# Reading an expert's down weights and bias where they lie, at a register's offset

## The chip, the cores and the metric

The kernel runs on one core of one Trainium2 chip, in one launch. What is measured is the device time of that core in microseconds (us). The core has five engines with instruction streams of their own: TensorE (PE in the profile, PEld for its weight loads), VectorE (DVE), ScalarE (ACT), GpSimd (POOL) and SyncE (SP, which here only issues DMAs). A q behind an engine's name (PEldq, ACTq) means the sequencer of that engine: its register instructions, waits and loads of a register.

## What is computed

A small audio tower: 16 sequences of 249 patches become tokens of 128 channels, a two-layer selective scan runs over them, and a mixture of experts closes it. The change touches only the last part. Cut to it:

```python
def moe(xf, Wr, br, W1, b1, W2, b2):            # xf: 3984 tokens x 128
    probs = softmax(xf @ Wr + br)               # 8 experts
    vals, idx = top_k(probs, 2)
    cw = (one_hot(idx, 8) * vals[..., None]).sum(axis=1)
    out = 0
    for e in range(8):
        h = relu(xf @ W1[e] + b1[e])            # 128 -> 512
        y = h @ W2[e] + b2[e]                   # 512 -> 128
        out = out + cw[:, e:e+1] * y
    return out
h = h + moe(layernorm(h), ...)
```

All of it is float32.

## The kernel before

The span has three stages. Until about 552 us the scan runs, tile by tile (a tile is two sequences), and the tokens of the finished tiles are routed: GpSimd scatters each token's row, with an indirect DMA (`scatter`, L434), into a queue in HBM that has a region for each expert. From about 552 to 723 us 70 blocks of 128 queued rows are worked off. From there to the end the results are read back, weighted and added (L1134 on VectorE, L490 on GpSimd).

The stage of the 70 blocks is the one that the change touches. Block m has 128 rows, all of one expert. Which expert it is stands in `table[0, 1, m]` in SBUF, since it depends on the data. The weights of all experts lie in SBUF from the start, in `moe_all`: `up_all` holds 8 times 516 columns (512 of the up weights, 4 of the bias), `down_all` 8 times 640 (512 of the down weights, 128 of the bias `b2`, the same in all partitions). What each engine does for block m:

- SP (`load`, L373 to L379) reads the queue row from the table into a register and fetches the block into `xg`, four buffers deep.
- TensorE (`turn`, L1388) runs three groups in a row: `up` of block m (L1367, four float32 matmuls of 128 x 128, each in two records of the profile, so 8), `turn_x`, a transpose of block m+1 (L1361), and `down` of block m-1 (L1376, again four matmuls and 8 records). Before `up` it waits for ScalarE's copies `up_copied` and `xT_ready`, before `down` for both halves of the relu (`relu_a`, `relu_v`) and for `down_copied`.
- ScalarE (`turn`) reads the expert of block m+1 into a register (L728), copies its up weights into one of two buffers `up_w` (L733), copies the transposed rows out of PSUM (L718), and does two of the four relus (L723).
- VectorE (`turn`, in its own block) does the other two relus (L1057), then `finish` of block m-1 (L1065: PSUM plus bias, into one of two buffers `ysb`), then reads the expert of block m+1 into a register (`expert_of`, L1069), copies the block's list of result rows (`goes`, L1052) and then that expert's 640 columns of down weights and bias into one of two buffers `down_w` (`copy_down`, L1048), on which `down` and a later `finish` work. In blocks 0 to 19 it also does pieces of the routing of the last tile and of the second half of the table (`beside`).
- GpSimd (`store_rows`) copies the list of result rows into `goes_now` (L463), waits for `y_ready`, and writes `ysb` to HBM with an indirect DMA (L468). `ysb[b]` is free for a new `finish` when the store of two blocks earlier has landed (`stored[b]`). In its `Fori` loop, from block 26 on, there is a tiny instruction on `held` (L467) ahead of each store. After the stores of blocks 10, 12, ... 24 comes one of the last tile's 8 scatters (L434).

The order on each engine is the order of the code. Blocks 8 to 67 run in `Fori` loops on TensorE, 20 to 67 on VectorE, 26 to 69 on GpSimd; the others are written out. The buffers `up_w`, `down_w` and `hid` lie in `hc_all`; `xT` and `ysb` in `hT`.

The whole of the copy and of its use:

```python
def copy_down(e, b):
    nc.vector.tensor_copy(down_w[b][:], down_all[:, bass.ds(e, 1), :]...).then_inc(down_copied, 1)
# TensorE
pe.wait_ge(down_copied, m + 1)
ins = nc.tensor.matmul(bank(4 + b, 128), hid[b][:, f, :], down_w[b][:, 128 * f:128 * (f + 1)], ...)
# VectorE, in finish
nc.vector.tensor_tensor(ysb[b][:], bank(4 + b, 128), down_w[b][:, HIDDEN:DOWN], ALU.add)
```

Of the kernel before, what the change touches and what calls it, by code (L numbers as in the profile page):

```python
# [7 lines left out]
EXPERTS, HIDDEN, TOP = 8, 512, 2  # L8
# [12 lines left out]
FCH = HIDDEN // 128  # L21
# [11 lines left out]
UP, DOWN = HIDDEN + FCH, HIDDEN + CHANNELS  # L33


def audio_tower(nc, x_rows, w_tok, pos, a_cols, w_dt, w_b, w_c, w_lin, w_dec, vecs, w_r, b_r, w_up, w_down,
# [7 lines left out]
    with ExitStack() as ctx:  # L44
# [3 lines left out]
        def sem(name):  # L48
            return ctx.enter_context(nc.semaphore(name))
# [26 lines left out]
        down_all = moe_all[:, EXPERTS * UP:].rearrange("p (e n) -> p e n", e=EXPERTS)  # L76
# [22 lines left out]
        hc_all = sb("hc_all", [128, 8 * TOK])  # L99
# [42 lines left out]
        def lay(store, at, n, parts=128):  # L142
            return [store[0:parts, at + b * n:at + (b + 1) * n] for b in range(2)]
# [1 line left out]
        xT = lay(hT, 0, 128)  # L145
        ysb = lay(hT, 256, CHANNELS)
        up_w = lay(hc_all, 0, UP)
        down_w = lay(hc_all, 2 * UP, DOWN)
        hid = [v.rearrange("p (f m) -> p f m", f=FCH) for v in lay(hc_all, 2 * (UP + DOWN), FCH * 128)]

        yb = moe_all[0:CHUNK, 0:TILES * TOP * CHUNKS * CHANNELS].rearrange("p (t j k d) -> p t j k d", t=TILES, j=TOP, k=CHUNKS)

# [2 lines left out]
        def bank(k, n=TOK, p=128):  # L155
            return psum[0:p, k * BANK:k * BANK + n]
# [46 lines left out]
        t_step, t_cols, t_rows, t_ready = (sem(n) for n in ("t_step", "t_cols", "t_rows", "t_ready"))  # L203
        xg_in = [sem(f"xg_in{b}") for b in range(4)]
        goes_set = sem("goes_set")
        turned, xT_ready, goes_ready, up_copied, down_copied = (sem(n) for n in ("turned", "xT_ready", "goes_ready", "up_copied", "down_copied"))
        up_done, relu_a, relu_v, down_done, y_ready = (sem(n) for n in ("up_done", "relu_a", "relu_v", "down_done", "y_ready"))
        stored = [sem(f"stored{b}") for b in range(2)]
        yb_in = [sem(f"yb_in{t}") for t in range(TILES)]
# [46 lines left out]
        def early(x, n):  # L256
            return isinstance(x, int) and x < n
# [525 lines left out]
        def _(dve):  # L783
# [260 lines left out]
            dve.wait_ge(moe_in, 32)  # L1044
            dve.wait_ge(t_ready, 1)

            def copy_down(e, b):
                nc.vector.tensor_copy(down_w[b][:], down_all[:, bass.ds(e, 1), :].rearrange("p e n -> p (e n)")).then_inc(down_copied, 1)  # L1048

            def copy_goes(m, q, nth):  # L1050
                dve.wait_ge(xg_in[q], 16 * nth)
                nc.vector.tensor_copy(goes[:, bass.ds(m, 1)], xg[q][:, CHANNELS:ROW].bitcast(i32)).then_inc(goes_ready, 1)  # L1052
# [6 lines left out]
                ins.then_inc(relu_v, 1)  # L1059

            def finish(b, n, before_):
                dve.wait_ge(down_done, n)
                if before_ is not None:
                    dve.wait_ge(stored[b], 16 * before_)
                nc.vector.tensor_tensor(ysb[b][:], bank(4 + b, 128), down_w[b][:, HIDDEN:DOWN],  # L1065
                                        ALU.add).then_inc(y_ready, 1)

            def expert_of(m):
                return dve.value_load(table[0:1, 1, bass.ds(m, 1)], min_val=0, max_val=EXPERTS - 1)  # L1069

            def turn(m, q, nth, done_before, is_last=False):

                b, o = q % 2, 1 - q % 2
                relus(b, m + 1)
                if done_before is not None:
                    finish(o, m, None if early(done_before, 1) else done_before)
                if not is_last:
                    e = expert_of(m + 1)
                    copy_goes(m + 1, (q + 1) % 4, nth)
                    if not early(m, 1):  # L1080
                        dve.wait_ge(y_ready, m)
                    copy_down(e, o)

            copy_down(expert_of(0), 0)
            route_norm(TILES - 1, k=3)
            copy_goes(0, 0, 1)
            for n in range(3):
# [52 lines left out]
        def _(pe):  # L1140
# [228 lines left out]
                ins.then_inc(up_done, 1)  # L1369

            def down(b, m):
                pe.wait_ge(relu_a, m + 1)
                pe.wait_ge(relu_v, m + 1)
                pe.wait_ge(down_copied, m + 1)
                for f in range(FCH):
                    ins = nc.tensor.matmul(bank(4 + b, 128), hid[b][:, f, :],  # L1376
                                           down_w[b][:, 128 * f:128 * (f + 1)], start=(f == 0), stop=(f == FCH - 1))
                ins.then_inc(down_done, 1)

            pe.wait_ge(r_filled, TILES - 1)  # L1380
# [91 lines left out]
```

## Time and profile before

| | us |
|---|---|
| median of 3 runs | 754.8 |
| lowest, highest | 753.24, 757.56 |
| the profiled execution | 753.3 |
| its span, first to last instruction | 751.5 |
| TensorE busy in the span | 545.1 (73%) |
| VectorE busy | 626.4 (83%) |
| ScalarE busy | 405.6 (54%) |
| GpSimd busy | 470.5 (63%) |

The profile is of one execution: 1.8 us of its 753.3 lie outside the span. The shares are means over stages with different limits: VectorE's 83% comes from the scan, where it is busy in nine tenths of every slice. The chain of waits, which is followed back from the last instruction, runs through TensorE's `up` and `down` for most of the 70 blocks. TensorE's busy time there has to be read with care, since the ends of matmuls are modelled and its records overlap. GpSimd's time between instructions counts as idle even where it prepares the next DMA.

### The profile page before, as it was taken

What the parts mean: (1) busy time and instruction counts of PE and PEld (TensorE: products, weight loads), DVE (VectorE), ACT (ScalarE), POOL (GpSimd) and SP (SyncE); (2) the same over time, 40 slices, a digit from 0 to 9 for tenths busy, and PEclk for the clock granted to TensorE, in tenths of its full rate; (3) what the DMA queues carried; (4) which work ended last, traced back from release to release, by engine and by line L of the source; (5) the groups of instructions that cost most, each with busy time, mean ns of one, the idle gap of its engine ahead of it and who ended that gap; (6) DMA issues with size and microseconds to landing.
All of it is one profiled execution on the core that took longest, in us unless ns stands there. A gap on an engine that the chain in (4) does not pass through costs nothing. (4 is left out here: it accounts for less than half of the span.)

```text
span 751.5 us, 12063 instructions
## 1 busy us (share of the span) xinstructions
PE 545.1 (73%) x2590; PEld 287.1 (38%) x2590; DVE 626.4 (83%) x1245; ACT 405.6 (54%) x818; POOL 470.5 (63%) x394
## 2 busy tenths in 40 slices
PE   3576766776877778777777777757569977999920
PEld 1121222223223223223222322213249867999920
DVE  2189999999999999999999999598837754777748
ACT  1454665675566666666666555443346644666610
POOL 0036556565588578668758857666845566777753
PEclk9965986998998798798699788756769999999965
DMA  9679377667475585756846748184012222221235
GB/s 252 202 191 218 105 181 181 165 172 190 118 198 149 151 210 138 182 150 153 206 121 186 188 127 201 52 209 101 19 43 61 68 67 67 66 64 57 63 130 211
DMA packets 70624, 105.38 MB, mean 140 GB/s; under 512 B 13849, under 2 KB 64926, under 8 KB 70336
## 3 DMA queue, kind: packets, MB, share of 16 engines
q1 hardware_dynamic: 60672, 91.53, 47.2%
q0 software_dynamic: 7616, 9.31, 4.5%
q10 hardware_dynamic: 2304, 4.20, 1.5%
q8 instruction: 10, 0.16, 0.1%
q14 instruction: 22, 0.18, 0.1%
HBM read 81.28 MB, written 15.98 MB: 129 GB/s over the span
## 5 line engine op out<-in xcount | busy, mean ns | idle before, releaser
L445 POOL TENSOR_TENSOR hc_all<-state_all,C 128x996 f32<-128x996 f32 x128 | 280.8, 2194 | 187.6 <-DVE state_all L945 159.1
L945 DVE TENSOR_TENSOR_SCAN state_all<-decay,psum 128x498 f32<-128x498 f32 x256 | 300.1, 1174 | 0.0
L1297 PE MATMUL psum<-S_dx,spreadr 128*128 128x498 f32 x256 | 160.8, 638 | 98.8 <-DVE state_all L945 91.7
L650 ACT ACTIVATE decay<-spreadt,acol 128x496 f32<-128x496 f32 x256 | 177.6, 705 | 74.0 <-DVE state_all L945 68.3
L924 DVE TENSOR_TENSOR psum<-psum,B 128x498 f32<-128x498 f32 x256 | 168.2, 662 | 18.9 <-PE psum L1297 18.2
L1297 PEld LDWEIGHTS psum<-S_dx,spreadr 128*128 128x128 f32 x256 | 55.9, 220 | 256.5 <-DVE state_all L945 199.5
L468 POOL DMA_INDIRECT results<-hT,goes_now x70 | 70.4, 1006 | 44.9 <-issue 22.3
L434 POOL DMA_INDIRECT queue<-staged,seats x64 | 83.3, 1302 | 23.9 <-issue 14.5
L1213 PE MATMUL psum<-hc_all,gath 128*32 128x498 f32 x512 | 85.6, 750 | 9.8 <-POOL hc_all L445 9.8
L1376 PE MATMUL psum<-hc_all 128*128 128x128 f32 x560 | 77.9, 283 | 11.9 <-DVE hc_all L1057 11.3
L1367 PE MATMUL psum<-hT,hc_all 128*128 128x128 f32 x560 | 78.6, 285 | 0.7 <-ACT hT L718 0.7
L1376 PEld LDWEIGHTS psum<-hc_all 128*128 128x128 f32 x560 | 69.6, 195 | 15.4 <-issue 14.3
L733 ACT COPY hc_all<-moe_all 128x516 f32 x70 | 43.5, 622 | 54.8 <-DVE hc_all L1057 52.6
L1367 PEld LDWEIGHTS psum<-hT,hc_all 128*128 128x128 f32 x560 | 70.7, 197 | 2.0 <-issue 1.0
L723 ACT ACTIVATE hc_all<-psum,hc_all 128x128 f32<-128x128 f32 x140 | 44.2, 371 | 0.7 <-PE psum L1367 0.7
L1057 DVE TENSOR_SCALAR hc_all<-psum,hc_all 128x128 f32<-128x128 f32 x140 | 42.1, 342 | 0.5 <-PE psum L1367 0.4
L1065 DVE TENSOR_TENSOR hT<-psum,hc_all 128x128 f32<-128x128 f32 x70 | 19.9, 285 | 21.3 <-DMA results<-hT,goes_now 15.7
L1048 DVE COPY hc_all<-moe_all 128x640 f32 x70 | 35.6, 509 | 1.9 <-issue 1.1
L1052 DVE COPY goes<-xg 128x1 int32 (+1 forms) x70 | 10.7, 153 | 31.7 <-issue 31.4
L1172 PE MATMUL psum<-Y,wdt 128*128 128x498 f32 x32 | 27.5, 958 | 12.8 <-DVE Y L809 11.8
L538 ACT CAST dx_hi<-dx 128x498 fp32r<-128x498 f32 x16 | 9.7, 608 | 36.8 <-DVE dx L821 36.8
L1213 PEld LDWEIGHTS psum<-hc_all,gath 128*32 128x32 f32 x512 | 11.5, 123 | 42.6 <-POOL hc_all L445 24.6
(169 smaller groups left out, 635.1 us busy)
## 6 DMA issues: line engine op xcount, KB each, us to landing
spreadt<-steps SPq DMA_DIRECT2D x256, 249.0 KB, 4.1
xg<-queue SPq DMA_DIRECT2D x70, 64.5 KB, 1.9
steps<-dt SPq DMA_DIRECT2D x16, 249.0 KB, 2.7
S_dx<-dx_hi SPq DMA_DIRECT2D x32, 124.5 KB, 3.8
S_dx<-dx_lo SPq DMA_DIRECT2D x32, 124.5 KB, 2.2
moe_all<-w_down SPq DMA_DIRECT2D x1, 2560.0 KB, 15.2
moe_all<-w_up SPq DMA_DIRECT2D x1, 2064.0 KB, 9.1
moe_all<-results SPq DMA_DIRECT2D x8, 256.0 KB, 6.8
```

The source lines that it names most:

```text
L434: nc.gpsimd.indirect_dma_start(out=queue, out_offset=bass.IndirectOffsetOnAxis(ap=seats[0:n, j, k:k + 1], axis=0), in_=staged[0:n, j, k, : ...
L445: nc.gpsimd.tensor_tensor(hc_all[:, (i % 8) * TOK:(i % 8 + 2) * TOK].rearrange("p (g n) -> p g n", g=2), state_all[:, i % 4:i % 4 + 2, :], ...
L468: nc.gpsimd.indirect_dma_start(out=results, out_offset=bass.IndirectOffsetOnAxis(ap=goes_now[b][:], axis=0), in_=ysb[b][:], in_offset=None ...
L650: nc.scalar.activation(decay[i % 4][:, :, 1:LENGTH], spreadt[i % AHEAD][:, :, 1:LENGTH], ACT.Exp, scale=acol[:, layer, group(i):group(i) + ...
L723: ins = nc.scalar.activation(hid[b][:, f, :], up_out(b, f), ACT.Relu, bias=up_w[b][:, HIDDEN + f:HIDDEN + f + 1])
L733: nc.scalar.copy(up_w[b][:], up_all[:, bass.ds(e, 1), :].rearrange("p e n -> p (e n)")).then_inc(up_copied, 1)
L924: nc.vector.tensor_tensor(bank(DX + i % 4), bank(DX + i % 4), B[par][:], ALU.mult).then_inc(b_done, 1)
L945: nc.vector.tensor_tensor_scan(state[i % 4], decay[i % 4][:].rearrange("p b t -> p (b t)"), bank(DX + i % 4), 0.0, ALU.mult, ALU.add).then ...
L1213: ins = nc.tensor.matmul(psum[32 * quad:32 * quad + 32, NSUM * BANK:NSUM * BANK + TOK], gath[:, group(i) % 4, :], hc[i % 8][:], start=Fals ...
L1297: nc.tensor.matmul(bank(DX + i % 4), spreadr[:, g % 8, :], S_dx[par][:, g // 8, :], start=True, stop=True).then_inc(rep_dx, 1)
L1367: ins = nc.tensor.matmul(up_out(b, f), up_w[b][:, 128 * f:128 * (f + 1)], xT[b][:], start=True, stop=True)
L1376: ins = nc.tensor.matmul(bank(4 + b, 128), hid[b][:, f, :], down_w[b][:, 128 * f:128 * (f + 1)], start=(f == 0), stop=(f == FCH - 1))
```

## The change

VectorE's `copy_down` is gone, with its 70 copies of 640 columns, the semaphore `down_copied`, the two buffers `down_w`, and the wait for `y_ready` ahead of each copy. `hid` moves to the place of `down_w` in `hc_all`. TensorE's `down` reads the expert of its block from the table into a register of its own, before it waits for the relus, and its four matmuls take their moving operand from `down_all` at that register's offset. VectorE's `finish` takes the bias from `down_all` in the same way, and its read of the expert's number moves from behind `finish` to its start: it now reads the number of the block that it finishes.

```diff
-        down_w = lay(hc_all, 2 * UP, DOWN)
-        hid = [v.rearrange("p (f m) -> p f m", f=FCH) for v in lay(hc_all, 2 * (UP + DOWN), FCH * 128)]
+        hid = [v.rearrange("p (f m) -> p f m", f=FCH) for v in lay(hc_all, 2 * UP, FCH * 128)]
...
-            def copy_down(e, b):
-                nc.vector.tensor_copy(down_w[b][:], down_all[:, bass.ds(e, 1), :].rearrange("p e n -> p (e n)")).then_inc(down_copied, 1)
-
...
             def finish(b, n, before_):
+                e = expert_of(n - 1)
                 dve.wait_ge(down_done, n)
                 if before_ is not None:
                     dve.wait_ge(stored[b], 16 * before_)
-                nc.vector.tensor_tensor(ysb[b][:], bank(4 + b, 128), down_w[b][:, HIDDEN:DOWN],
+                nc.vector.tensor_tensor(ysb[b][:], bank(4 + b, 128),
+                                        down_all[:, bass.ds(e, 1), HIDDEN:DOWN].rearrange("p e n -> p (e n)"),
                                         ALU.add).then_inc(y_ready, 1)
...
                 if not is_last:
-                    e = expert_of(m + 1)
                     copy_goes(m + 1, (q + 1) % 4, nth)
-                    if not early(m, 1):
-                        dve.wait_ge(y_ready, m)
-                    copy_down(e, o)
-
-            copy_down(expert_of(0), 0)
+
...
             def down(b, m):
+                e = pe.value_load(table[0:1, 1, m:m + 1] if isinstance(m, int) else table[0:1, 1, bass.ds(m, 1)],
+                                  min_val=0, max_val=EXPERTS - 1)
                 pe.wait_ge(relu_a, m + 1)
                 pe.wait_ge(relu_v, m + 1)
-                pe.wait_ge(down_copied, m + 1)
                 for f in range(FCH):
                     ins = nc.tensor.matmul(bank(4 + b, 128), hid[b][:, f, :],
-                                           down_w[b][:, 128 * f:128 * (f + 1)], start=(f == 0), stop=(f == FCH - 1))
+                                           down_all[:, bass.ds(e, 1), 128 * f:128 * (f + 1)].rearrange("p e n -> p (e n)"),
+                                           start=(f == 0), stop=(f == FCH - 1))
                 ins.then_inc(down_done, 1)
```

TensorE, one block in its last `Fori` loop, before. `ISA` and `REGISTER_ALU` are register instructions of the sequencer.

```order
L1367 MATMUL psum<-hT,hc_all 128x128 [waits up_copied,xT_ready]
L1367 MATMUL psum<-hT,hc_all 128x128 x3
L1360 ISA
L1361 MATMUL psum<-ident,xg 128x128 [waits xg_in1]
L1376 MATMUL psum<-hc_all 128x128 [waits down_copied,relu_v,relu_a]
L1376 MATMUL psum<-hc_all 128x128 x3
L1364 REGISTER_ALU
```

The same block in the changed kernel (its line numbers are lower by 5 or 6: L1361 is `up`, L1355 `turn_x`, L1366 the read of the expert, L1371 `down`). `TENSOR_LOAD` reads the word of the table into a register.

```order
L1361 MATMUL psum<-hT,hc_all 128x128 [waits up_copied,xT_ready]
L1361 MATMUL psum<-hT,hc_all 128x128 x3
L1354 ISA
L1355 MATMUL psum<-ident,xg 128x128 [waits xg_in1]
L1366 ISA
L1366 TENSOR_LOAD table
L1366 ISA x2
L1371 ISA [waits relu_v,relu_a]
L1371 MATMUL psum<-moe_all,hc_all 128x128
L1371 ISA
```

Between the transpose and `down` stand four new rows of the sequencer, and each of the four matmuls of `down` has a register instruction of its own ahead of it, of which the first now carries the wait for the relus.

VectorE, one block in its `Fori` loop, before: relus, `finish`, the read of the expert, `goes`, the copy.

```order
L1057 TENSOR_SCALAR hc_all<-psum,hc_all 128x128 [waits up_done]
L1057 TENSOR_SCALAR hc_all<-psum,hc_all 128x128
L1064 ISA [waits down_done]
L1065 TENSOR_TENSOR hT<-psum,hc_all 128x128 [waits stored1]
L1069 ISA
L1069 TENSOR_LOAD table
L1069 ISA x2
L1051 ISA
L1052 ISA [waits xg_in1]
L1052 COPY goes<-xg 128x1
L1048 ISA [waits y_ready]
L1048 COPY hc_all<-moe_all 128x640
```

And in the changed kernel (L1053 the relus, L1067 the read, L1062 `finish`, L1048 now `goes`):

```order
L1053 TENSOR_SCALAR hc_all<-psum,hc_all 128x128 [waits up_done]
L1053 TENSOR_SCALAR hc_all<-psum,hc_all 128x128
L1067 ISA
L1067 TENSOR_LOAD table
L1067 ISA x2
L1061 ISA [waits down_done]
L1062 ISA [waits stored1]
L1062 TENSOR_TENSOR hT<-psum,moe_all 128x128
L1047 ISA
L1048 ISA [waits xg_in1]
L1048 COPY goes<-xg 128x1
```

The read stands ahead of `finish` instead of behind it, `finish` has one register instruction more, and the copy with its wait has left the end of the block. The instructions of ScalarE, GpSimd and SP are as they were.

## Rows read from the trace of the kernel before

**Rows 1.** Busy time by stage: engine busy us (records), then clock, DMA, GB/s.
```profile
590.00:640.00 50.00, 38.18 (x305) 35.94 (x305) 28.31 (x107) 23.50 (x71) 33.30 (x46) 0.97 0.26 68
640.00:715.00 75.00, 74.90 (x646) 73.67 (x645) 52.37 (x188) 49.80 (x152) 53.61 (x114) 1.00 0.21 62
```

**Rows 2.** Timeline of POOL's stores, blocks 28 and 68: start, duration, line, idle before.
```profile
640.80 0.99 POOL L468 DMA_INDIRECT results<-hT,goes_now  x1 [0.51 <-DMA results<-hT,goes_now]
...
719.95 0.99 POOL L468 DMA_INDIRECT results<-hT,goes_now  x1 [0.52 <-issue]
```

**Rows 3.** Timeline of DVE, one block in the even stretch.
```profile
662.39 0.60 DVE L1057 TENSOR_SCALAR hc_all<-psum,hc_all 128x128 f32<-128x128 f32 x2
662.91 0.28 DVE L1065 TENSOR_TENSOR hT<-psum,hc_all 128x128 f32<-128x128 f32 x1
663.73 0.15 DVE L1052 COPY goes<-xg 128x1 int32 x1 [0.54 <-issue]
663.89 0.50 DVE L1048 COPY hc_all<-moe_all 128x640 f32 x1
```

**Rows 4.** Groups on POOL, 588 to 641 us (three), then 641 to 718 (two).
```profile
L468 POOL DMA_INDIRECT results<-hT,goes_now x20 | 20.6, 1032 | 16.2 <-POOL goes_now L463 6.2 <-DVE goes L1052 4.7 <-issue 3.1
L434 POOL DMA_INDIRECT queue<-staged,seats x8 | 10.4, 1295 | 2.4 <-issue 1.2 <-DVE hT L1065 0.6 <-DVE goes L1052 0.6
L463 POOL COPY goes_now<-goes 128x1 int32<-128x1 int32 (+1 forms) x19 | 4.4, 233 | 0.2
...
L468 POOL DMA_INDIRECT results<-hT,goes_now x40 | 39.8, 994 | 18.7 <-issue 18.2 <-DMA results<-hT,goes_now 0.5
...
L463 POOL COPY goes_now<-goes 128x1 int32 x39 | 7.6, 194 | 0.3
```

**Rows 5.** L434 by itself (min, median, max ns); timeline of POOL and DVE.
```profile
L434 POOL DMA_INDIRECT queue<-staged,seats x8: 1208/1280/1487, 591.0 to 631.7; - x8
...
605.35 0.35 POOL L463 COPY goes_now<-goes 128x1 int32<-128x1 int32 x1
...
604.89 0.77 DVE L1048 COPY hc_all<-moe_all 128x640 f32 x1
```

**Rows 6.** Timeline of PE, DVE and POOL, blocks 6 to 10.
```profile
579.64 1.06 PE L1367 MATMUL psum<-hT,hc_all 128*128 128x128 f32 x8
580.64 1.06 PE L1376 MATMUL psum<-hc_all 128*128 128x128 f32 x8
581.54 1.06 PE L1367 MATMUL psum<-hT,hc_all 128*128 128x128 f32 x8
...
582.49 0.28 DVE L1065 TENSOR_TENSOR hT<-psum,hc_all 128x128 f32<-128x128 f32 x1
...
580.97 1.04 POOL L468 DMA_INDIRECT results<-hT,goes_now  x1 [1.01 <-DVE goes L1052]
583.61 0.98 POOL L468 DMA_INDIRECT results<-hT,goes_now  x1 [1.40 <-DVE goes L1052]
...
589.70 1.04 POOL L468 DMA_INDIRECT results<-hT,goes_now  x1 [0.98 <-DVE hT L1065]
```

**Rows 7.** Sequencer work by line (min, median, max ns); then PE's timeline in the scan.
```profile
L728 ACTq FUSED_REGOPS  x97: 46/152/158, 562.9 to 713.5; - x97
L728 ACTq TENSOR_LOAD <-table x68: 273/278/693, 562.6 to 712.9; - x68
...
L1374 PEldq EVENT_SEMAPHORE  x70: 51/523/1417, 562.1 to 717.7; - x70
...
L1198 PEldq FUSED_REGOPS  x4: 56/56/56, 208.0 to 392.7; - x4
...
208.08 1.07 PE L1197 MATMUL psum<-lin,wdec 128*128 128x498 f32 x2
208.98 1.00 PE L1198 MATMUL psum<-hT,ident 128*128 x2
```

**Rows 8.** Timeline of POOL, the store of block 23.
```profile
628.47 1.00 POOL L468 DMA_INDIRECT results<-hT,goes_now  x1 [2.02 <-issue]
```

More of the change, by code:

```diff
@@ L205, in audio_tower @@
         goes_set = sem("goes_set")
-        turned, xT_ready, goes_ready, up_copied, down_copied = (sem(n) for n in ("turned", "xT_ready", "goes_ready", "up_copied", "down_copied"))
+        turned, xT_ready, goes_ready, up_copied = (sem(n) for n in ("turned", "xT_ready", "goes_ready", "up_copied"))
         up_done, relu_a, relu_v, down_done, y_ready = (sem(n) for n in ("up_done", "relu_a", "relu_v", "down_done", "y_ready"))
@@ L1064, in finish @@
                     dve.wait_ge(stored[b], 16 * before_)
-                nc.vector.tensor_tensor(ysb[b][:], bank(4 + b, 128), down_w[b][:, HIDDEN:DOWN],
+                nc.vector.tensor_tensor(ysb[b][:], bank(4 + b, 128),
+                                        down_all[:, bass.ds(e, 1), HIDDEN:DOWN].rearrange("p e n -> p (e n)"),
                                         ALU.add).then_inc(y_ready, 1)
             def expert_of(m):
-                return dve.value_load(table[0:1, 1, bass.ds(m, 1)], min_val=0, max_val=EXPERTS - 1)
+                return dve.value_load(table[0:1, 1, m:m + 1] if isinstance(m, int) else table[0:1, 1, bass.ds(m, 1)],
+                                      min_val=0, max_val=EXPERTS - 1)
             def turn(m, q, nth, done_before, is_last=False):
@@ L1371, in down @@
             def down(b, m):
+                e = pe.value_load(table[0:1, 1, m:m + 1] if isinstance(m, int) else table[0:1, 1, bass.ds(m, 1)],
+                                  min_val=0, max_val=EXPERTS - 1)
                 pe.wait_ge(relu_a, m + 1)
                 pe.wait_ge(relu_v, m + 1)
-                pe.wait_ge(down_copied, m + 1)
                 for f in range(FCH):
                     ins = nc.tensor.matmul(bank(4 + b, 128), hid[b][:, f, :],
-                                           down_w[b][:, 128 * f:128 * (f + 1)], start=(f == 0), stop=(f == FCH - 1))
+                                           down_all[:, bass.ds(e, 1), 128 * f:128 * (f + 1)].rearrange("p e n -> p (e n)"),
+                                           start=(f == 0), stop=(f == FCH - 1))
                 ins.then_inc(down_done, 1)
```

## The prediction, made before the changed kernel ran

> **What bounds the kernel now.** I read the table of busy time by stage first, since the change touches only the 70 blocks. From 640 to 715 us [rows 1] TensorE looks like the bound, with 74.90 of 75 us busy. That is where a reader can go wrong: the ends of its records are modelled, and it is busy to the rim also when it is held back a little in each block. So I looked for what keeps the beat. The timeline of GpSimd [rows 2] shows the store of block 28 at 640.80 and that of block 68 at 719.95: 79.15 us over 40 blocks, 1.979 each. The group of these stores [rows 4] has 18.2 us of idle time with "issue" as its end, and 0.5 us behind a DMA: GpSimd waits there for nobody. It is self-paced, by 0.994 for the store, 0.194 for `goes_now`, the small instruction on `held`, and the preparation of the next store. TensorE's own floor is read where nothing holds it: two `up` groups start at 579.64 and 581.54 [rows 6], 1.90 apart. So GpSimd is the bound there by 0.08 us a block, and TensorE is next.
>
> VectorE is third. Its block [rows 3] is relus at 662.39, `finish` at 662.91, 0.54 us idle with nothing to wait for (the read of the expert's number), `goes` at 663.73, the copy at 663.89 for 0.50. Its beat is GpSimd's, through the landing of the store of two blocks earlier. Taking 0.5 us from an engine that is held back by another gives nothing by itself.
>
> From 590 to 640 us [rows 1] no engine but GpSimd is near its limit: 33.30 of 50 us busy, and that leaves out the fixed preparation ahead of each store (the 0.77 us in [rows 6]). It carries the eight scatters of the last tile there, and it is the bound again.
>
> **The change, part by part.**
>
> *The 70 copies on VectorE.* 0.50 us each [rows 3]. From block 28 on they go at no gain, because GpSimd's beat covers them. With that cover gone (a faster GpSimd) TensorE would be late next, after 0.08 us a block, 3 us over 40 blocks.
>
> *What the copies do to GpSimd.* This is where I expect the gain. In [rows 5] a `goes_now` copy on GpSimd, normally 0.19, takes 0.35 while VectorE's copy lies beside it, which itself takes 0.77 instead of 0.50. One of the two holds up the other. In the even stretch these meetings fall on `held` and are absorbed: the beat stays 1.979. Between 588 and 641 us they fall on the path. I take the excess from the group means [rows 4]: stores 1032 against 994 ns, 20 of them, 0.76 us; scatters 1295 against the shortest of 1208 [rows 5], 8 of them, 0.70; `goes_now` 233 against 194, 19 of them, 0.74. Together 2.20 us, and all of it on GpSimd's chain. Bounds: nothing of it, if the excess has another cause, and 2.2. I take 2.2, since the row with both engines long at once is near to a proof.
>
> By the Trainium skill (SBUF — State Buffer, "SBUF: two separate sides") a VectorE copy in a two-port mode and GpSimd exclude each other for a whole instruction, and descriptors of GpSimd's DMAs cannot be written meanwhile; the rows above agree. By that rule none of the remaining VectorE work of the loop (PSUM sources, one input from SBUF) would hold GpSimd.
>
> *The first blocks.* Up to block 10 stores often wait for `finish`. Block 7 shows a late VectorE: `down` ends at 580.64 + 1.06 = 581.70, `finish` starts at 582.49 behind copy, routing and relus, and the store starts at 583.61 [rows 6]. Without the copy (and with 0.79 us to win) `finish` could follow `down`, and the store is then set by GpSimd: 580.97 + 1.04 + 0.19 + 0.77 = 582.97, 0.64 earlier. The store of block 10 shows 0.98 of idle time where 0.77 is the fixed part, another 0.21 that may or may not go. Between 0 and 0.85; I take 0.7, by the nearer row.
>
> *The moved read on VectorE.* The same number of reads. It now runs beside the relus (0.60 us) instead of behind `finish`. In the trace everything between the start of `finish` and that of `goes` is 663.73 - 662.91 = 0.82, which bounds the read from above. So a `finish` that follows the relus at once may start up to 0.3 us later than now; one that waits for a landing or for `down` doesn't care. `store_rows` needs `y_ready` only when GpSimd comes to it, and in the even stretch it never waits for it. Nothing.
>
> *The new read on TensorE.* No register is loaded on TensorE in this trace, so I bound it. The nearest rows are ScalarE's [rows 7]: 278 ns for the load in the median, 46 and 152 for the register instructions around it, some 0.5 us, or with VectorE's 0.82 as the upper end, 0.5 to 0.8 us a block. It is in TensorE's queue behind `up` and the transpose, ahead of the wait for the relus. What hides it is the work that the array already has in hand: from the first `up` record to the first `down` record it has 580.64 - 579.64 = 1.00 us [rows 6]. That the sequencer does run ahead is shown by L1374, the wait ahead of `down` [rows 7]: it shows 523 ns in the median for all 70 blocks, and that is time in which the sequencer stood and the array worked on. The load takes the place of a wait. On VectorE and ScalarE the load doesn't wait for the engine to empty either: with it inside, [rows 3] have only 0.54 us of idle time. So I take nothing. If the cover were absent the cost would be 0.5 to 0.8, less 0.08 of slack, in each of some 60 blocks: 25 to 43 us. What is queued behind the load is `down`, and behind that the next `up`; VectorE's `finish`, and so the stores, wait for them.
>
> The Trainium skill gives the load a floor of about 600 ns (DMA: Bandwidth & Descriptors, "Latency and other measured facts"). [rows 7] show 273 at the least, so the rule is not met on ScalarE. With 600 in place of 278 the read would be some 0.8 us, still inside 1.00.
>
> *The register instruction ahead of each matmul of `down`.* The scan has the same form: the matmul at L1198 takes its moving operand at a register's offset, its register instruction takes 56 ns, and it starts at 208.98, before the modelled end of L1197 (208.08 + 1.07) [rows 7]. A matmul of `down` has 1.06 / 4, some 0.25 us, to cover 56 ns. Nothing; at the worst four times 56 ns a block, 0.22, less the slack of 0.08: 0.14 times 60 blocks, 8 us.
>
> *The dropped waits* (`down_copied`, `y_ready`) are met before the relus' in the even stretch. Nothing. After the last store the reading back and the sums are the same.
>
> **The sum.** 0.76 + 0.70 + 0.74 + 0.7 = 2.9 us, from the profiled execution's 753.3 to 750.4 (span 751.5 to 748.6). That execution is 1.5 us under the median of the three runs, 754.8; on the median the forecast is 754.8 - 2.9 = 751.9.
>
> **The rivals.**
>
> *TensorE becomes the bound (slower).* Its slack is 0.08 us a block, and every block gets a load and eight or so sequencer instructions. It decides from 0.08 us of uncovered time on. For it: the narrow slack, and that no load on TensorE is in the trace. Against it: the idle 523 ns of the sequencer at L1374 and the matmul at L1198. Its mild form, the register instructions uncovered, costs 8 us and gives 754.8 - 2.9 + 8 = 760. Its full form, the load uncovered, costs 25 to 43 us and gives 777 to 795.
>
> *GpSimd's excess stays (no change).* The long instructions between 588 and 641 us could come from DMA traffic of the same stretch, with the scatters as the only new thing in it. Against it stands the pair in [rows 5], and that the excess is spread over copies and DMAs alike. Only the first blocks' 0.7 us would go: 754.1.
>
> *More than the sum (faster).* The store of block 23 has 2.02 us of idle time ahead of it instead of 0.77 [rows 8], right behind a scatter that met a VectorE copy. If that is a late effect of the meeting, 1.25 us more go: 754.8 - 4.15 = 750.6. I don't take it, since one row in 70 has it and nothing in the rows names its cause.
>
> **How the numbers follow.** The forecast has 0.54, with a range of its own from 750.8 to 753.6 (half of the 2.2, or 1.1 more than the sum). More than the sum 0.17, the excess stays 0.14, TensorE's mild form 0.10, its full form 0.05. A measurement of this kernel tells about 0.5%, 3.8 us, from no change. Faster by more than that means under 751.0: the 0.17, and 0.08 from the forecast's lower end, 0.25. Slower means over 758.6: 0.13 (most of TensorE's two forms). The rest is 0.62. For 8 in 10 the range goes from 749.5, under the larger gain, to 758.0, which leaves out the slower forms (0.13 or so) and the rim below (0.05).
>
> **What would show it.** In the profile after: GpSimd's beat from block 28 on still 1.98 us; stores, scatters and `goes_now` between 588 and 641 us at 994, 1208 and 194 ns in the mean; the store of block 7 within 2.0 us of that of block 6. On TensorE: `up` to `up` at the latest every 1.98 us, and the first record of `down` no more than 0.11 us behind the transpose. VectorE's busy time falls by some 35 us with nearly nothing on the clock. The prediction is wrong if the beat after block 28 is another one: over 1.98 would be TensorE's register work, under it would mean that GpSimd was not self-paced.

## The result, and the profile after

| | before | after |
|---|---|---|
| median, us (20 runs each, in turn on the same chips) | 755.0 | 753.0 |
| lowest, highest | 752.54, 757.89 | 749.54, 755.26 |
| profiled execution, time and span | 753.3, 751.5 | 753.1, 751.2 |

The ratio is 0.9968, with a 95% interval of 0.9956 to 0.9980: 2.4 us less, between 1.5 and 3.3. The interval leaves out 1, so the kernel is faster, if by less than the 0.5% that the prediction took for what a measurement can tell. The median is 1.1 us from the forecast's 751.9. The two spans differ by only 0.3 us, because in this execution the scan itself ran later: GpSimd's last product of the scan starts at 537.96 before and at 540.04 after, and nothing in that stage was changed. So I compare the stage of the blocks by itself, from there on.

In the table the starts of GpSimd's stores cut that stage; each column is the difference of two starts in its timeline. The experiments stand in it too, each told further down.

```
us                      scan end  stores  stores  stores   stores  last    whole
                        to store 0  0-10   10-28   28-68   68-69   store   stage
                                                                   to end
before                    29.41    22.32   51.10   79.15    2.71   28.80   213.50
after                     29.73    21.77   49.53   79.34    1.98   28.85   211.19
e1 idle copy              29.75    22.32   50.05   84.69    1.98   28.79   217.57
e2 idle copy from 10      29.72    22.02   50.35   84.77    1.98   28.81   217.64
e3 idle reduce from 10    29.67    22.17   49.51   79.20    1.98   28.74   211.27
e4 two reads, TensorE     29.70    24.51   49.36   95.81    1.98   29.03   230.39
e5 three reads, TensorE   28.41    29.99   57.47  123.50    2.57   28.91   270.85
e8 TensorE's half alone   29.43    22.38   50.90   79.10    1.98   28.81   212.59
e6 after, goes_now moved  29.69    21.23   41.36   76.41    1.96   28.89   199.55
e7 before, goes_now moved 29.41    22.57   43.71   76.13    1.81   28.79   202.41
e9 e6, read moved first   29.71    22.45   41.36   76.48    1.82   28.73   200.54
```

The stage is 2.3 us shorter: 1.57 between the stores of blocks 10 and 28, where the last tile's scatters are, 0.55 before them, 0.73 at the very end, and 0.5 given back, 0.32 ahead of store 0 and 0.19 in the even stretch.

The groups on GpSimd from 590 to 642 us, after, answer to [rows 4] (two us later, as the stage began two us later):

```profile
L467 POOL DMA_INDIRECT results<-hT,goes_now x20 | 19.9, 993 | 16.3 <-POOL goes_now L462 8.5 <-DVE goes L1048 4.2 <-issue 3.6
L433 POOL DMA_INDIRECT queue<-staged,seats x8 | 10.2, 1276 | 2.4 <-issue 2.1 <-DVE goes L1048 0.3
L462 POOL COPY goes_now<-goes 128x1 int32<-128x1 int32 (+1 forms) x19 | 3.7, 194 | 0.2
```

Stores and `goes_now` have come down to what they cost in the even stretch: 1032 to 993 and 233 to 194 ns. The scatters hardly moved, 1295 to 1276. The excess that went is 20 x 0.039 + 19 x 0.039 + 8 x 0.019 = 0.78 + 0.74 + 0.15 = 1.67 us, against the 1.57 that the stretch lost.

The even stretch after, in GpSimd's timeline (blocks 28 and 68), then in the groups of VectorE and of GpSimd from 641 to 718 us:

```profile
641.06 0.99 POOL L467 DMA_INDIRECT results<-hT,goes_now  x1 [0.51 <-issue]
...
720.40 0.99 POOL L467 DMA_INDIRECT results<-hT,goes_now  x1 [0.52 <-issue]
```

```profile
L1053 DVE TENSOR_SCALAR hc_all<-psum,hc_all 128x128 f32<-128x128 f32 x78 | 23.6, 344 | 2.2 <-issue 2.2
L1062 DVE TENSOR_TENSOR hT<-psum,moe_all 128x128 f32<-128x128 f32 x39 | 11.4, 292 | 39.3 <-DMA results<-hT,goes_now 39.3
```

```profile
L467 POOL DMA_INDIRECT results<-hT,goes_now x39 | 38.7, 993 | 20.2 <-issue 20.2
```

The beat is (720.40 - 641.06) / 40 = 1.984, as in [rows 2]. VectorE has 0.5 us a block to spare and spends it waiting: `finish` now stands idle for 39.3 us, all of it until a store has landed. VectorE's busy time over the span fell from 626.4 to 591.8 us, and GpSimd's stores wait for nobody, as before. By stage (columns as in [rows 1]):

```profile
590.00:640.00 50.00, 40.67 (x324) 37.69 (x323) 19.12 (x93) 25.39 (x75) 32.38 (x47) 0.97 0.28 70
640.00:715.00 75.00, 74.96 (x650) 72.83 (x649) 34.14 (x149) 51.99 (x154) 51.93 (x115) 1.00 0.23 62
```

TensorE's new sequencer work, by line (min, median, max ns), and its records of one block:

```profile
L1366 PEldq FUSED_REGOPS  x130: 46/151/165, 564.9 to 717.3; - x130
L1366 PEldq TENSOR_LOAD <-table x70: 297/303/981, 564.3 to 717.0; - x70
L1366 PEldq SEQ_ASSERT  x70: 18/18/28, 565.1 to 717.5; - x70
...
L1371 PEldq FUSED_REGOPS  x280: 46/46/65, 565.3 to 718.1; - x140
```

```profile
661.76 1.06 PE L1361 MATMUL psum<-hT,hc_all 128*128 128x128 f32 x8
662.65 0.27 PE L1355 MATMUL psum<-ident,xg 128*128 128x128 f32 x1
662.76 1.06 PE L1371 MATMUL psum<-moe_all,hc_all 128*128 x8
663.65 1.06 PE L1361 MATMUL psum<-hT,hc_all 128*128 128x128 f32 x8
```

The load takes 303 ns in the median, and the register instruction ahead of a matmul 46. `down` starts 0.11 us behind the transpose, one record's distance: the read leaves no hole in the array's work.

Two stores beside those of [rows 6] and one beside [rows 8], in GpSimd's timeline:

```profile
583.41 0.98 POOL L467 DMA_INDIRECT results<-hT,goes_now  x1 [1.09 <-DVE goes L1048]
...
585.36 0.98 POOL L467 DMA_INDIRECT results<-hT,goes_now  x1 [0.77 <-POOL goes_now L462]
...
629.35 1.01 POOL L467 DMA_INDIRECT results<-hT,goes_now  x1 [2.02 <-issue]
```

Block 7's store follows block 6's after 1.95 us, where it was 2.64. The gap ahead of block 23's store is 2.02 us, unchanged.

### The profile page after: what moved, and what is told of

Its sections match the earlier page's. It is cut to its first block and busy times, and to the rows that moved or that the text cites. A ratio compares the mean times of both kernels' runs of the same rounds, so it can differ in the third digit from the quotient of the medians.

```text
span 751.2 us, 12544 instructions
## 1 busy us (share of the span) xinstructions
PE 548.5 (73%) x2590; PEld 286.1 (38%) x2591; DVE 591.8 (79%) x1175; ACT 407.2 (54%) x818; POOL 466.4 (62%) x394
## 5 line engine op out<-in xcount | busy, mean ns | idle before, releaser
L1291 PE MATMUL psum<-S_dx,spreadr 128*128 128x498 f32 x256 | 162.6, 648 | 97.6 <-DVE state_all L944 90.8
L1207 PE MATMUL psum<-hc_all,gath 128*32 128x498 f32 x512 | 88.8, 777 | 9.8 <-POOL hc_all L444 9.7
L1371 PE MATMUL psum<-moe_all,hc_all 128*128 x560 | 78.7, 285 | 10.1 <-DVE hc_all L1053 9.1
L1062 DVE TENSOR_TENSOR hT<-psum,moe_all 128x128 f32<-128x128 f32 x70 | 20.4, 292 | 78.1 <-DMA results<-hT,goes_now 69.5
L1361 PE MATMUL psum<-hT,hc_all 128*128 128x128 f32 x560 | 76.9, 282 | 0.7 <-ACT hT L717 0.7
L1371 PEld LDWEIGHTS psum<-moe_all,hc_all 128*128 128x128 f32 x560 | 69.6, 195 | 15.3 <-issue 14.2
L1361 PEld LDWEIGHTS psum<-hT,hc_all 128*128 128x128 f32 x560 | 70.6, 198 | 2.1 <-issue 1.0
L1053 DVE TENSOR_SCALAR hc_all<-psum,hc_all 128x128 f32<-128x128 f32 x140 | 42.3, 344 | 7.4 <-PE psum L1361 4.3
L1224 PE MATMUL psum<-wr,xn 128*128 128x8 f32 x64 | 16.0, 377 | 14.2 <-DVE xn L839 14.2
L717 ACT COPY hT<-psum 128x128 f32<-128x128 f32 x70 | 18.4, 263 | 12.6 <-PE psum L1355 12.1
```

Of the source, the lines that this page charges most:

```text
L1207: ins = nc.tensor.matmul(psum[32 * quad:32 * quad + 32, NSUM * BANK:NSUM * BANK + TOK], gath[:, group(i) % 4, :], hc[i % 8][:], start=Fals ...
L1291: nc.tensor.matmul(bank(DX + i % 4), spreadr[:, g % 8, :], S_dx[par][:, g // 8, :], start=True, stop=True).then_inc(rep_dx, 1)
L1361: ins = nc.tensor.matmul(up_out(b, f), up_w[b][:, 128 * f:128 * (f + 1)], xT[b][:], start=True, stop=True)
```

## The experiments

**Is it the copy, and where it stands?** e1 puts an idle copy of the same 640 columns back on VectorE, into a buffer that nobody reads, right behind `goes`; e2 does it from block 10 on.

```diff
                 if not is_last:
                     copy_goes(m + 1, (q + 1) % 4, nth)
+                    nc.vector.tensor_copy(idle[o][:], down_all[:, 0:1, :].rearrange("p e n -> p (e n)"))
```

> The changed kernel, and in each block VectorE makes a copy of 640 columns, as long as the one that was removed and at its old place behind goes, from the weights into columns that nobody reads, with no semaphore. Theory (the gain is GpSimd held up by VectorE's copies): back to the time of before, ratio to before 0.999 to 1.001, and between stores 10 and 28 the store means about 1035 ns and goes_now about 235 ns, as before. Rival (the gain is the dropped waits, the shorter chain of VectorE or the moved read): stays at 0.997, stores at 993 ns.

> The same idle copy, but only from block 10 on. Theory: stores 10 to 28 take 51.1 us again instead of 49.5, so 1.6 us come back, ratio 0.999; the first ten blocks keep their 0.5 us. Rival as above: 0.997.

Measured: 759.1 (ratio to before 1.0066, 1.0044 to 1.0088) and 759.2 (1.0059, 1.0039 to 1.0078). Not the time of before, but 4 us more. The table says where: in the even stretch, 84.7 in place of 79.3, though the stretch with the scatters costs only 0.5 to 0.8 more. One block of e1 there, from the timeline of VectorE and GpSimd, with the store that runs when the copy begins:

```profile
660.75 1.00 POOL L468 DMA_INDIRECT results<-hT,goes_now  x1 [0.51 <-issue]
...
661.25 0.15 DVE L1049 COPY goes<-xg 128x1 int32 x1
...
661.32 0.74 DVE L1079 COPY hc_all<-moe_all 128x640 f32<-128x640 f32 x1
...
661.76 0.34 POOL L463 COPY goes_now<-goes 128x1 int32 x1
...
662.18 0.18 POOL L467 TENSOR_TENSOR held<-ident 1x1 f32<-1x1 f32 x1
```

and the same piece of the kernel before:

```profile
661.59 0.19 POOL L463 COPY goes_now<-goes 128x1 int32 x1
...
661.86 0.18 POOL L467 TENSOR_TENSOR held<-ident 1x1 f32<-1x1 f32 x1
...
661.98 0.49 DVE L1048 COPY hc_all<-moe_all 128x640 f32 x1
```

In the kernel before, the read of the expert and the wait for `y_ready` put the copy off until GpSimd was past `goes_now`; it fell on `held` or on the preparation of the store. In e1 nothing puts it off. It starts 0.44 us ahead of `goes_now`, and that one takes 0.34 instead of 0.19: 0.15 on a chain of 1.98. Of the 40 blocks `goes_now` is so lengthened in 26 and the store itself in 10, and in the same stretch of the kernel before neither ever is. Measured: 84.69 / 40 = 2.117, 0.13 more. The mechanism was the one I had in mind, but I had left out the place, which is worth more than the whole change.

The even stretch of e1 also shows who waits for whom, by when a copy starts after the start of the store beside it. The 10 that start 0.42 to 0.55 us into the store keep their 0.48, and the store ends 0.12 behind the copy. One of them:

```profile
645.82 1.15 POOL L468 DMA_INDIRECT results<-hT,goes_now  x1 [0.52 <-issue]
646.36 0.48 DVE L1079 COPY hc_all<-moe_all 128x640 f32<-128x640 f32 x1
```

The 21 that start 0.55 to 0.79 into it all end 1.31 behind the store's start, wherever they started, so they take 0.52 to 0.76; the store keeps its 0.99, and `goes_now` ends 0.03 or 0.04 behind the copy. The block at 660.75 is one of these. The 5 that start at 0.85 to 1.02 keep their 0.48 again, and `goes_now` ends 0.04 or 0.05 behind them. So the copy is held up by the store, and `goes_now` by the copy.

**Is it VectorE's work, or this kind of it?** e3 puts a reduction of 416 columns in the copy's place, which reads SBUF and takes 0.576 us, longer than the copy's 0.50.

```diff
+                    if not early(m, 10):
+                        nc.vector.tensor_reduce(out=idle[o][:, 0:1], in_=down_all[:, 0, 0:416], axis=AX.X, op=ALU.max)
```

> As e2, but the idle work of VectorE from block 10 on is a reduction of 416 columns to one, about as long (0.5 us), instead of a copy. Theory (it is the copy's hold on what it shares with GpSimd, not VectorE's time): stores 10 to 28 stay at 49.5 us with store means of 993 ns, ratio 0.997. Rival (it is the time that VectorE is busy, or any reading of SBUF beside GpSimd): as e2, 0.999.

Its group on VectorE, then GpSimd's groups, from 590 to 642 us:

```profile
L1080 DVE TENSOR_REDUCE hc_all<-moe_all 128x1 f32<-128x416 f32 x20 | 11.5, 576 | 0.0
```

```profile
L468 POOL DMA_INDIRECT results<-hT,goes_now x19 | 18.9, 994 | 15.8 <-POOL goes_now L463 7.8 <-DVE goes L1049 5.0 <-issue 3.1
L434 POOL DMA_INDIRECT queue<-staged,seats x8 | 10.2, 1278 | 2.4 <-issue 2.1 <-DVE goes L1049 0.3
L463 POOL COPY goes_now<-goes 128x1 int32<-128x1 int32 (+1 forms) x19 | 3.7, 194 | 0.2
```

Measured: 753.0, ratio 0.9969 (0.9954 to 0.9983), the time of the kernel after. VectorE is as busy as before, or busier, and GpSimd's instructions keep their short durations. Of the reductions 49 lie beside a store and 44 beside a `goes_now`, and no such store takes more than 1.01 us and no `goes_now` more than 0.20. So neither the time that VectorE spends nor its reading of SBUF costs anything. Its writing doesn't either: in the kernel after, the relus write 256 columns a block beside 49 stores and 45 `goes_now`, and none of these is longer either. What is left is the copy from SBUF to SBUF. This agrees with the Trainium skill (SBUF — State Buffer, "Who interferes with whom"): an operation with at most one SBUF input, outside the two-port modes, leaves GpSimd alone. The other side of the rule, that one of the two is blocked for the other's whole instruction, shows in e1 between the copy and `goes_now`, which ends 0.03 to 0.05 behind it. For a store it doesn't hold as it stands: a copy of e1 that lies from 0.37 to 0.86 us in the store of block 57 leaves both at their own length, 0.49 and 0.99.

**Is the rest of the change worth nothing?** e8 is the kernel before with TensorE's half alone; VectorE's copy, read and wait stay where they were.

```diff
             def down(b, m):
+                e = pe.value_load(table[0:1, 1, ...], min_val=0, max_val=EXPERTS - 1)
                 ...
-                pe.wait_ge(down_copied, m + 1)
...
-                                           down_w[b][:, 128 * f:128 * (f + 1)], ...)
+                                           down_all[:, bass.ds(e, 1), 128 * f:128 * (f + 1)]..., ...)
```

> The kernel before with TensorE's half of the change alone: the down projection reads the store of all experts at a register's offset and no longer waits for VectorE's copy; the copy itself stays where it was, behind VectorE's read and its wait for y, and the finish reads the copied bias. Theory (the whole gain of the change comes from VectorE's copies no longer meeting GpSimd's work; TensorE's reads are hidden and the wait it loses was never late): the time of the kernel before, ratio 0.999 to 1.001; GpSimd's stores of blocks 10 to 27 still about 1035 ns in the mean, its goes_now copy about 235 ns there, the stretch from store 10 to store 28 about 51.1 us, and the beat of blocks 28 to 68 1.98 us. Rival 1 (the dropped wait is what gained): the time of the kernel after, ratio about 0.997, with stores still at 1035 ns. Rival 2 (a register operand costs TensorE time that the change hid behind its gain): slower than before by 1 to 2 us.

Measured: 754.8, ratio 1.0001 (0.9988 to 1.0013). Stores 10 to 28 take 50.90 us, the beat is 1.978. GpSimd's groups from 590.6 to 643.6 us (the stretch of [rows 4], by 2.6 us later as this scan ended later):

```profile
L468 POOL DMA_INDIRECT results<-hT,goes_now x20 | 20.3, 1014 | 16.0 <-POOL goes_now L463 8.6 <-issue 3.4 <-DVE goes L1052 2.5
L434 POOL DMA_INDIRECT queue<-staged,seats x8 | 10.9, 1366 | 2.4 <-issue 1.2 <-DVE goes L1052 0.6 <-DVE hT L1065 0.6
L463 POOL COPY goes_now<-goes 128x1 int32<-128x1 int32 (+1 forms) x19 | 4.1, 217 | 0.1
```

The dropped wait gains nothing, and the read costs nothing. The excess over the kernel after is here 20 x 0.021 + 19 x 0.023 + 8 x 0.090 = 1.6 us, nearly the same sum as in the kernel before, but this time most of it lies in the scatters. In these two profiles the copies cost the same, and fall on other instructions.

**How well is TensorE's read hidden?** e4 and e5 issue the read two and three times in each block; the results of the added ones are not used.

```diff
                 e = pe.value_load(table[0:1, 1, ...], min_val=0, max_val=EXPERTS - 1)
+                pe.value_load(table[0:1, 1, ...], min_val=0, max_val=EXPERTS - 1)
```

> The changed kernel with a second read of the expert's number into a register on TensorE in each block, unused. Theory (the read is hidden because the sequencer runs ahead of the array, by the work of up and the transpose, 1.0 us): one read with its register instructions is 0.8 us in the trace of the changed kernel, a second adds 0.65 to 0.8 and overruns the cover and the 0.08 us of slack by 0.35 to 0.6 us in some 60 blocks, 20 to 36 us more. Rival (a read costs the array nothing, however many): no change against the changed kernel, ratio 0.997.

> The same with a third read. Theory: nothing hides it any more, 0.65 to 0.8 us in each of 68 blocks on top of the kernel with two, 44 to 54 us more. Rival: no change.

Measured: 772.1 (ratio 1.0230, 1.0202 to 1.0258), then 814.8 (1.0793, 1.0760 to 1.0827). The beat goes from 1.98 over 2.40 to 3.09 us. The first read is free, the second costs 19 us over the kernel after, and the third another 43, 0.69 a block and so the whole of a read. I had put the second at 20 to 36 and the third at 44 to 54; both came out just under that. The weight loads of `down`, from 641 to 718 us, in e4 and in e5:

```profile
L1373 PEld LDWEIGHTS psum<-moe_all,hc_all 128*128 128x128 f32 x253 | 30.6, 191 | 16.1 <-issue 16.1
```

```profile
L1375 PEld LDWEIGHTS psum<-moe_all,hc_all 128*128 128x128 f32 x200 | 24.2, 191 | 29.4 <-issue 29.4
```

16.1 us of idle time over 32 blocks is 0.5 each, ended by "issue": the sequencer was late, nobody else. The cover ahead of `down`, `up` and the transpose with 1.0 us, holds one read (some 0.7) and not two (1.4).

**What is next, if GpSimd is faster?** e6 takes `goes_now` from GpSimd to VectorE, behind `finish`. GpSimd's copy and its wait are gone; `held` keeps GpSimd's order with a semaphore of its own. e7 makes the same edit in the kernel before.

```diff
-                pool.wait_ge(goes_ready, n)
-                nc.gpsimd.tensor_copy(goes_now[b][:], goes[:, bass.ds(m, 1)]).then_inc(goes_set, 1)
                 pool.wait_ge(goes_set, n)
...
                 dve.wait_ge(down_done, n)
+                dve.wait_ge(goes_ready, n)
...
                                         ALU.add).then_inc(y_ready, 1)
+                nc.vector.tensor_copy(goes_now[b][:], ...goes, column n - 1...).then_inc(goes_set, 1)
```

> The changed kernel, and GpSimd's copy of the list of result rows (goes_now, 0.19 us on its chain) is made by VectorE behind finish. Theory (GpSimd's beat of 1.98 us is the bound from store to store, TensorE's floor is 1.90): stores 10 to 28 lose 0.2 us each, 3.6 us, and 28 to 68 fall to TensorE's floor, 3.2 us less; about 746. If the register instructions of TensorE cost more than its slack, the beat stays near 1.98 and the gain is 3.6 us at most.

> The same edit on the kernel before, with VectorE's copies of 640 columns kept. Theory: VectorE's own chain (relus 0.60, finish 0.28, read 0.54 idle, goes 0.15, copy 0.50) is already 1.98 long and gets 0.15 more, so the beat becomes 2.1 and the kernel loses where the changed one gains: 755 to 760, some 10 us above e6. That would show what the change is worth once GpSimd is not the bound. Rival (VectorE's chain has slack): equal to e6 but for the 1.6 us of the meetings.

Measured: e6 740.7, ratio 0.9803 (0.9779 to 0.9828), e7 743.1, ratio 0.9842 (0.9814 to 0.9870). e6 beats both kernels, by some 14 and 12 us (each of the two was compared with the kernel before on its own chips), and was expected at about 746. The surprise is the stretch of the scatters, 8.2 us shorter than in the kernel after, 0.45 a block where the copy is 0.19. GpSimd's timeline there, e6:

```profile
603.64 0.98 POOL L467 DMA_INDIRECT results<-hT,goes_now  x1 [0.37 <-issue]
604.93 1.34 POOL L434 DMA_INDIRECT queue<-staged,seats  x1 [0.30 <-issue]
606.58 1.00 POOL L467 DMA_INDIRECT results<-hT,goes_now  x1 [0.31 <-issue]
```

The 0.77 us ahead of a store, which I had taken as fixed, was in part a wait of GpSimd for its own copy: only when `goes_now` was written did it begin with the store. With the list written by another engine earlier on, 0.30 to 0.75 us remain in blocks 10 to 28; only ahead of the stores of blocks 22 and 23 is it more (1.13 and 1.07), where the profile names VectorE's list as what ended the wait. In the even stretch e6 runs at 1.910 us a block, TensorE's floor of 1.90 from [rows 6].

e7 is a miss of mine. I expected that in the kernel before VectorE could not follow, as its chain fills 1.98 us with the copy in it. It can, with a beat of 1.903. VectorE in e7:

```profile
659.81 0.28 DVE L1068 TENSOR_TENSOR hT<-psum,hc_all 128x128 f32<-128x128 f32 x1
660.00 0.15 DVE L1070 COPY goes_now<-goes 128x1 int32 x1
660.37 0.15 DVE L1054 COPY goes<-xg 128x1 int32 x1 [0.22 <-issue]
660.54 0.49 DVE L1050 COPY hc_all<-moe_all 128x640 f32 x1
661.02 0.61 DVE L1059 TENSOR_SCALAR hc_all<-psum,hc_all 128x128 f32<-128x128 f32 x2
661.54 0.28 DVE L1068 TENSOR_TENSOR hT<-psum,hc_all 128x128 f32<-128x128 f32 x1
```

In this block it is 1.73 us from `finish` to `finish`, and the idle time at the read is 0.22, not the 0.54 of [rows 3]. Over the even stretch of e7 it is 0.12 to 0.71, 0.42 in the median, where the kernel before has 0.56. There the wait for a landing had held VectorE's sequencer: it goes on at 662.88, when the store has landed, and only then comes to the read, at 662.98, behind the start of `finish`. In the block of e7 the read starts 0.27 us ahead of `finish`. The profile showed this as "issue". Still e6 is 2.45 us faster than e7 (4 runs each, the slowest of e6 under the fastest of e7), as much as the change brings by itself. It is gained up to block 28 (1.3 and 2.4 us); behind it the copies meet GpSimd's stores (1108 ns in the mean from 635 to 708 us, 993 in e6), and TensorE covers that:

```profile
L468 POOL DMA_INDIRECT results<-hT,goes_now x39 | 43.2, 1108 | 19.9 <-issue 19.9
```

So with TensorE as the bound in both, 1.910 with reads on it and 1.903 without, TensorE's register work is seen with no cover from GpSimd's beat: under 0.01 us a block.

e9 is e6 with the read of the expert ahead of the relus, to see whether VectorE is last anywhere.

```diff
+                e = expert_of(m - 1) if done_before is not None else None
                 relus(b, m + 1)
```

> The kernel of e6 (VectorE keeps goes_now, GpSimd's copy is gone) with VectorE's read of the expert's number ahead of its relus instead of behind them, where it follows the wait for the landing of a store. Theory (in the blocks 28 to 68 of e6 TensorE alone sets the beat of about 1.91 us, and in the blocks 0 to 28 GpSimd's stores do, so VectorE's chain is nowhere last): no more than 1 us better than e6, some 740 us, beat of blocks 28 to 68 still 1.90 to 1.91 us. Rival (VectorE's chain of finish, add, copies, relus and read is still last somewhere, mostly in the blocks 10 to 28): 3 to 6 us faster than e6, some 735 to 737 us. A read ahead of the relus also holds them back by its 0.3 us: if TensorE then waits for the hidden layer, it is up to 0.2 us per block, some 10 us, slower.

Measured: 741.1, ratio 0.9815 (0.9792 to 0.9838), the time of e6. From block 10 on the table shows no difference; the first ten blocks are 1.2 us longer, perhaps since the read holds the relus back, which I have not traced. Behind block 10 VectorE's read is on no path that matters.

## Why the prediction held, and where it did not

**GpSimd sets the beat, and VectorE's 0.5 us buy nothing in the even stretch.** Right: 1.979 and 1.984 us a block, and the 0.5 us turned into a wait for landings.

**The copies hold GpSimd up.** Right, as e3 and e1 show, for stores (0.76 forecast, 0.78 found) and for `goes_now` (0.74, 0.74). How they do it was read too simply from the pair in [rows 5]. In the kernel before, the store of block 15 had started 0.55 us ahead of that copy:

```profile
604.34 1.00 POOL L468 DMA_INDIRECT results<-hT,goes_now  x1 [0.79 <-DVE hT L1065]
```

The copy ends 1.32 us behind this start, as in e1. Its 0.77 is therefore not due to `goes_now`: the store held up the copy, and the copy held up `goes_now`. So the pair shows the two taking turns, but not, as the prediction has it, shut out for a whole instruction: the copy ran in part beside the store. Nor was there much for `held` to absorb in the even stretch: 33 of its 40 keep their 0.18 us.

The step that was mis-sized is the scatters' term: 0.70, of which 0.15 came. I had measured the excess against the shortest of the group. But the scatters have two sizes: 125 rows for the first two chunks of a list and 124 for the other two, and they take about 1.21 and 1.34 us also where no copy is beside them. In the kernel after, GpSimd's timeline, chunks 1 and 2:

```profile
598.28 1.21 POOL L433 DMA_INDIRECT queue<-staged,seats  x1 [0.30 <-issue]
...
603.73 1.34 POOL L433 DMA_INDIRECT queue<-staged,seats  x1 [0.30 <-issue]
```

Of the eight only one was held up in the kernel before, by 0.15 us:

```profile
607.54 0.49 DVE L1048 COPY hc_all<-moe_all 128x640 f32 x1
607.76 1.49 POOL L434 DMA_INDIRECT queue<-staged,seats  x1 [0.30 <-DVE goes L1052]
```

**The first blocks, 0.7.** Block 7 did what was said, 0.69 us less and 1.95 behind block 6. But the ten blocks together gave 0.55, and even that is not sure. From store 0 to store 9 it is 20.14 us before and 19.81 after, but 19.87 in e2 and 20.21 in e3, whose code up to there is that of the kernel after. And store 0 comes 0.32 us later in every kernel that has VectorE's half of the change (29.67 to 29.75 against 29.41 to 29.43, e5 apart). VectorE's half had been put at nothing, and that is wrong here in two places, neither of them the moved read. First, `finish` of block 0 starts 0.04 us behind the modelled end of `down` before (566.15 and 566.19) and 0.16 after (568.42 and 568.58), as a register instruction now stands between its wait and itself; the prediction had a term for such instructions on TensorE and none on VectorE. Second, 8 us earlier the last tile's normalization (`xn`) follows ScalarE's result at once before, and 0.2 us late after:

```profile
558.00 0.57 ACT L592 ACTIVATE psum<-psum 128x498 f32<-128x498 f32 x1
558.60 0.67 DVE L840 TENSOR_TENSOR xn<-rcen,psum 128x498 f32<-128x498 f32 x1 [8.41 <-ACT psum L592]
```

```profile
560.10 0.57 ACT L591 ACTIVATE psum<-psum 128x498 f32<-128x498 f32 x1
560.87 0.67 DVE L839 TENSOR_TENSOR xn<-rcen,psum 128x498 f32<-128x498 f32 x1 [10.21 <-ACT psum L591]
```

Before, the first `copy_down` stands ahead of it and takes two of the waits upon itself, and a third is over at 549.7. After, they all stand ahead of `xn`, and two wait instructions of the sequencer (560.7 and 560.8) come between ScalarE's result and `xn`. The two places make 0.12 + 0.19 = 0.31 of the 0.32. Net 0.23 in the profiled pair, not 0.7.

**TensorE's read and register instructions cost nothing.** Right. The estimate of 0.5 to 0.8 us for a read holds (0.69 for the third read of e5), as does the cover of 1.00: one read goes under it, two don't. e8 and the pair e6 and e7 put the cost of it under what can be measured. By the Trainium skill's floor of some 600 ns for the load (DMA: Bandwidth & Descriptors, "Latency and other measured facts") the read, by the prediction's estimate some 0.8 us, would still have fitted; TensorE's load shows 303 in the median and 297 at the least, so the measurement decides against the 600 here.

**More than the sum.** The 2.02 us ahead of block 23's store are in the kernel after as before, and in e1, e3, e4 and e8 too, at the same store in each, with VectorE's copy or without. So it is no late effect of a meeting. In e6, e7 and e9, where GpSimd's copy is gone, the same store has 1.07, 1.44 and 1.68 us ahead of it, still more than the 0.30 of the store behind it. That it stays at one place of GpSimd's own stream is all that the runs say; its cause is open.

**The sum.** Forecast: 0.76 + 0.70 + 0.74 + 0.7 = 2.9. Found in the profiled pair: 1.57 (stores and `goes_now` 1.52, scatters 0.15, the rest of opposite sign) + 0.55 - 0.32 = 1.8, and two items of chance beside it. In the kernel before, the last `finish` waited 3.03 us for a store that landed late,

```profile
721.50 0.29 DVE L1065 TENSOR_TENSOR hT<-psum,hc_all 128x128 f32<-128x128 f32 x1 [3.03 <-DMA results<-hT,goes_now]
```

0.73 us on the path, which neither the kernel after nor e8, with the same VectorE code, shows. And in the kernel after one interval of the even stretch was 2.24, 0.19 or so in all. That the medians differ by 2.4 is compatible with 1.8 (the interval starts at 1.5). The time came nearer to the forecast than its terms deserved, and that is luck. The forecast's own range has a slip too: with half of the 2.2 us gone and the first blocks' 0.7 kept, its upper end is 753.0; the 753.6 leaves the 0.7 out.

## What to carry to other kernels

When an engine sheds work, first ask which engine sets the beat, and then whether the work shed was in that engine's way. Here 35 us of VectorE's copies were worth about 2 us, and 1.6 of it because they no longer held up GpSimd. Where such a copy stands can matter more than whether it is there: in its old place it cost about 2 us, and 0.8 us earlier against `goes_now` it cost 6. And a fixed-looking gap ahead of an engine's instruction may be a wait for that engine's own last one; moving `goes_now`, 70 tiny copies, brought 12 us, where removing 70 large ones brought 2.4.

For an excess, compare like with like: the same instruction with the same rows in an undisturbed stretch, not the shortest of a group.

## What the runs showed of the hardware that I had not expected

- An indirect DMA of 124 rows takes GpSimd longer than one of 125: 1.34 against 1.21 us, in the last tile of every kernel here that has no copy beside the scatter. I have no cause for it.
- A VectorE copy of 640 columns from SBUF to SBUF and GpSimd's work take turns, and it depends on some hundredths of a us who waits. In e1, a copy that starts 0.42 to 0.55 us into a store puts the store's end to 0.12 behind its own; one that starts 0.55 to 0.79 into it is itself held and ends 1.31 behind the store's start; and a `goes_now` beside it ends 0.03 to 0.05 behind it.
- GpSimd's preparation of an indirect store, 0.77 us behind its own copy of the list of rows, shrinks to 0.30 at the least when VectorE has written the list in good time.
- Reading a word of a table into a register of TensorE takes some 0.7 us of its sequencer with the checks around it (0.303 of it the load). One goes unseen under 1.0 us of queued matmuls; a second costs 0.41 a block, and a third its full 0.69.
- Register and wait instructions of the sequencer cost their time where they stand between the last wait and the instruction: 0.12 us for the one ahead of `finish`, 0.19 for the two waits ahead of `xn`, each in the one place where nothing else was later.
- "issue" as the end of an idle stretch can hide a wait: 0.56 us at VectorE's read, in the median, became 0.42, and 0.22 or less in some blocks, when the sequencer was not held by the landing of a store.
